# A two-layer graph kernel: the first layer norm of each row goes from VectorE to ScalarE and GpSimd, and two small tensors move to the other end of SBUF

## The edit

For the batches finished inside the loop (all but the last), `o + layernorm(o)` is no longer made by two passes of VectorE and one addition of GpSimd. VectorE makes a shift (minus mean times the inverse deviation), ScalarE writes `t = o * rstd + shift`, GpSimd multiplies `t` by gamma, adds ub to `o`, and one step later adds `t` to `o`. That is done at Z_STEP (5, 7, 9, 11), and the second statistics and the final pass are counted from S_STEP (8, 9, 11, 13). The loads of ub now follow GpSimd's addition, and the four row tiles of a batch are stored after the last of them is made. The last batch keeps the old way. The two small tensors `ident` (512 bytes in each partition) and `half_neg` (4 bytes) are taken from the right end of SBUF, so that everything allocated after them moves by that much.

```diff
-        ident = keep("ident", [P, P], F32)
-        half_neg = keep("half_neg", [P, 1], F32)
         bproj_row = keep("bproj_row", [P, D], F32)
         gamma_row = keep("gamma_row", [P, D], F32)
+
+
+        ident = whole.enter_context(nc.sbuf_tensor("ident", [P, P], F32, side="right"))
+        half_neg = whole.enter_context(nc.sbuf_tensor("half_neg", [P, 1], F32, side="right"))
 ...
-            shift = sb("o_shift", [P, T], F32)
+            shift = sb("o_shift", [P, T, 2], F32)
...
-            LN_STEP = [7, 9, 11, 13]
+
+            Z_STEP = [5, 7, 9, 11]
+            S_STEP = [8, 9, 11, 13]
...
-                return t[:], ub[:]
+                return o[:, n, :], ub[:]
...
+                    def store(b, n):
+                        sp.dma_start(out[b - 1, n * P:(n + 1) * P, :], o[:, n, :]).then_inc(y_stored, 16)
+
                     def finish(b, last=False):
-                        for n in range(T):
-
+                        for n in range(T - 1):
+                            if not last:
+                                sp.wait_ge(ub_added, b * 4 + (n - 3))
+                                load_ub(b, n + 1)
+
+                        for n in range(0 if last else T - 1, T):
                             sp.wait_ge(y_made, b * 4 + (n - 3))
-                            if not last and not (isinstance(b, int) and b == B - 1 and n == T - 1):
-                                load_ub(b + (n + 1) // T, (n + 1) % T)
-                            sp.dma_start(out[b - 1, n * P:(n + 1) * P, :], o[:, n, :]).then_inc(y_stored, 16)
+                            if not last and not (isinstance(b, int) and b == B - 1):
+                                load_ub(b + 1, 0)
+                            for row in range(n if last else 0, n + 1):
+                                store(b, row)
...
-                    def add_ub(b, n):
-                        if isinstance(b, int) and b == B:
-                            pool.wait_ge(last_u_loaded, 64)
-                        else:
-                            pool.wait_ge(u_loaded, b * 64 + 16 * (n - 3))
-                        pool.wait_ge(o_added, b * 4 + (n - 3))
-                        t_row, ub_row = rows_of(b, n)
+                    def add_ub(n):
+
+                        pool.wait_ge(last_u_loaded, 64)
+                        pool.wait_ge(o_added, n + 1)
+                        t_row, ub_row = rows_of(B, n)
                         pool.tensor_tensor(t_row, t_row, ub_row, ALU.add).then_inc(u_added, 1)
+
+                    def scale_and_add(b, n):
+                        pool.wait_ge(z_made, b * 4 + (n - 3))
+                        pool.tensor_tensor(t[:], t[:], gamma_row[:], ALU.mult).then_inc(gamma_done, 1)
+                        pool.wait_ge(u_loaded, b * 64 + 16 * (n - 3))
+                        pool.tensor_tensor(o[:, n, :], o[:, n, :], ub[:], ALU.add).then_inc(ub_added, 1)
+
+                    def add_z(b, n):
+                        pool.wait_ge(gamma_done, b * 4 + (n - 3))
+                        pool.wait_ge(ub_added, b * 4 + (n - 3))
+                        pool.tensor_tensor(o[:, n, :], o[:, n, :], t[:], ALU.add).then_inc(u_added, 1)
 
                     def batch(b, last_part=True, more=True):
                         for k in range(STEPS):
-                            if last_part and row_at(k - 2, LN_STEP) is not None:
-                                power(b, row_at(k - 2, LN_STEP), 1)
+                            if last_part and row_at(k - 1, S_STEP) is not None:
+                                power(b, row_at(k - 1, S_STEP), 1)
                             if k + 1 < STEPS or more:
                                 normalise(b, k + 1)
-                            if last_part and row_at(k - 1, LN_STEP) is not None:
-                                add_ub(b, row_at(k - 1, LN_STEP))
+                            if last_part and row_at(k - 1, Z_STEP) is not None:
+                                add_z(b, row_at(k - 1, Z_STEP))
+                            if last_part and row_at(k, Z_STEP) is not None:
+                                scale_and_add(b, row_at(k, Z_STEP))
                             if last_part and row_at(k, O_STEP) is not None:
                                 power(b, row_at(k, O_STEP), 0)
 
...
+                    def scaled(b, n):
+                        act.wait_ge(shift_made[0], b * 4 + (n - 3))
+                        if not (isinstance(b, int) and b == 1 and n == 0):
+                            act.wait_ge(u_added, b * 4 + (n - 4))
+                        act.activation(t[:], o[:, n, :], ACT.Identity, bias=shift[:, n, 0:1],
+                                       scale=rstd[:, n, 0:1]).then_inc(z_made, 1)
+
                     def result(b, n):
-                        act.wait_ge(shift_made, b * 4 + (n - 3))
-                        act.activation(o[:, n, :], rows_of(b, n)[0], ACT.Identity, bias=shift[:, n:n + 1],
+                        act.wait_ge(shift_made[1], b * 4 + (n - 3))
+                        act.activation(o[:, n, :], rows_of(b, n)[0], ACT.Identity, bias=shift[:, n, 1:2],
                                        scale=rstd[:, n, 1:2]).then_inc(y_made, 1)
 
...
-                            if last_part and row_at(k - 2, LN_STEP) is not None:
-                                result(b, row_at(k - 2, LN_STEP))
+                            if last_part and row_at(k - 1, S_STEP) is not None:
+                                result(b, row_at(k - 1, S_STEP))
+                            if last_part and row_at(k, Z_STEP) is not None:
+                                scaled(b, row_at(k, Z_STEP))
...
-                    def row_shift(b, n):
-                        dve.wait_ge(rstd_made[1], b * 4 + (n - 3))
-                        dve.tensor_scalar(shift[:, n:n + 1], mean_var[:, n, 1, 0:1], rstd[:, n, 1:2], -1.0,
-                                          ALU.mult, ALU.mult).then_inc(shift_made, 1)
+                    def row_shift(b, n, i):
+                        dve.wait_ge(rstd_made[i], b * 4 + (n - 3))
+                        dve.tensor_scalar(shift[:, n, i:i + 1], mean_var[:, n, i, 0:1], rstd[:, n, i:i + 1], -1.0,
+                                          ALU.mult, ALU.mult).then_inc(shift_made[i], 1)
...
-                            if last_part and row_at(k - 2, LN_STEP) is not None:
-                                row_shift(b, row_at(k - 2, LN_STEP))
+                            if last_part and row_at(k - 1, S_STEP) is not None:
+                                row_shift(b, row_at(k - 1, S_STEP), 1)
+                            if last_part and row_at(k, Z_STEP) is not None:
+                                row_shift(b, row_at(k, Z_STEP), 0)
...
-                            if last_part and row_at(k - 1, LN_STEP) is not None:
-                                last_statistics(b, row_at(k - 1, LN_STEP))
-                            if last_part and row_at(k, LN_STEP) is not None:
-                                add_layernorm(b, row_at(k, LN_STEP))
+                            if last_part and row_at(k, S_STEP) is not None:
+                                last_statistics(b, row_at(k, S_STEP))
```

More of the change, by code:

```diff
@@ L580, in graph_layers @@
             rstd_made = [sem(f"o_rstd_made{i}") for i in range(2)]
-            shift_made = sem("o_shift_made")
+            shift_made = [sem(f"o_shift_made{i}") for i in range(2)]
+            z_made = sem("z_made")
+            ub_added = sem("ub_added")
             gamma_done = sem("gamma_done")
+            t_made = sem("t_made")
             o_added = sem("o_added")
@@ L605, in graph_layers @@
             assert sum(FILL) == 48
-            assert LN_STEP[-1] + 2 < STEPS
+            assert S_STEP[-1] + 2 < STEPS
             def rows_of(b, n):
@@ L707, in _ @@
                         if 0 <= i - 1 < T:
-                            add_ub(B, i - 1)
+                            add_ub(i - 1)
                         if 0 <= i - 2 < T:
@@ L990, in first_statistics, with add_layernorm @@
                         statistics(b, n, 0, o[:, n, :])
[L992 to L996, removed]
+                    def add_layernorm(n):
+                        t_row = rows_of(B, n)[0]
                         dve.scalar_tensor_tensor(out=t_row, in0=o[:, n, :], scalar=mean_var[:, n, 0, 0:1],
                                                  in1=gamma_row[:], op0=ALU.subtract, op1=ALU.mult)\
-                            .then_inc(gamma_done, 1)
-                        dve.wait_ge(rstd_made[0], b * 4 + (n - 3))
-                        dve.wait_ge(gamma_done, b * 4 + (n - 3))
+                            .then_inc(t_made, 1)
+                        dve.wait_ge(rstd_made[0], B * 4 + (n - 3))
+                        dve.wait_ge(t_made, n + 1)
                         dve.scalar_tensor_tensor(out=t_row, in0=t_row, scalar=rstd[:, n, 0:1], in1=o[:, n, :],
@@ L1063, in _ @@
                         if 0 <= i - 1 < T:
-                            add_layernorm(B, i - 1)
```

(3 more changed lines are left out.)

## The computation

```python
x = _layernorm(x + (einsum('nm,bmd->bnd', adj, x) @ weight + bias))      # layer 0
# layer 1: masked attention with 8 heads of 64, the mask is adj == 0
qkv = (x @ w_qkv).reshape(b, n, 3, H, hd).transpose(2, 0, 3, 1, 4)
q, k, v = (qkv[0], qkv[1], qkv[2])
attn = jnp.einsum('bhnd,bhmd->bhnm', q, k) * scale
attn = jnp.where(attn_mask[None, None] == 0, -jnp.inf, attn)
attn = jax.nn.softmax(attn, axis=-1)
o = jnp.einsum('bhnm,bhmd->bhnd', attn, v).transpose(0, 2, 1, 3).reshape(b, n, d)
o = o @ w_proj + b_proj
mu = jnp.mean(o, axis=-1, keepdims=True)
var = jnp.mean(jnp.square(o - mu), axis=-1, keepdims=True)
ln = (o - mu) * jax.lax.rsqrt(var + LN_EPS) * ln_gamma + ln_beta
x = _layernorm(x + o + ln)                                               # x here is layer 0's result
```

## The kernel as it stood

| | before |
|---|---|
| median of the timed runs | 3717.84 us |
| the profiled execution's own time, and its span | 3719.2 us, 3717.4 us |
| TensorE busy | 3600.8 us (97%) |
| VectorE busy | 2878.2 us (77%) |
| ScalarE busy | 2140.3 us (58%) |
| GpSimd busy | 1538.6 us (41%) |
| 900 to 1,800 us: TensorE / VectorE / ScalarE / GpSimd busy | 882.89 / 737.00 / 569.16 / 348.02 us |
| 1,800 to 2,700 us: the same | 882.38 / 738.81 / 569.81 / 349.15 us |
| 2,700 to 3,600 us: the same | 881.86 / 738.84 / 568.50 / 349.78 us |
| one batch of 16 steps in the attention stage, from the timeline | 89.8 us, so 5.6 us a step |
| GpSimd's normalisation of the probabilities in a step | 0.24 + 1.34 us |

### Profiler output for the unedited kernel

The page is one execution under the profiler, slowest core; times in us unless marked ns, Lnnn a source line. Parts: engine busy times, 40 slices in busy tenths (PEclk is TensorE's granted clock), DMA queues, the critical chain, the costliest instruction groups (busy, mean ns, idle before and its releaser), DMA issues.

```text
span 3717.4 us, 64437 instructions
## 1 busy us (share of the span) xinstructions
PE 3600.8 (97%) x18960; PEld 2879.1 (77%) x18960; DVE 2878.2 (77%) x6681; ACT 2140.3 (58%) x4505; POOL 1538.6 (41%) x2311
## 2 busy tenths in 40 slices
PE   8999999989999999999999999999999999999996
PEld 6888888867777777777777777777777777777775
DVE  7666666646888888888888888888888888888887
ACT  4343444436666666666666666666666666666664
POOL 4555555522333333334333333333343333333334
PEclk9999999999999999999999999999999999999998
DMA  6555555531111111111111111111111111111110
GB/s 195 178 181 181 181 181 178 175 101 37 56 45 45 45 45 45 45 45 45 45 46 50 45 45 51 45 45 45 51 45 45 47 49 45 45 45 45 47 55 32
DMA packets 344957, 276.18 MB, mean 74 GB/s; under 512 B 13664, under 2 KB 275808, under 8 KB 344928
## 3 DMA queue, kind: packets, MB, share of 16 engines
q1 hardware_dynamic: 344928, 275.83, 24.8%
HBM read 141.56 MB, written 134.22 MB: 74 GB/s over the span
## 4 chain that ended last, share of the span: by engine, by line
PE 34%; issue 21%; POOL 16%; DVE 6%; ACT 1%; POOLq 0%; DVEq 0%
PE bank L789 10%; POOL probs L670 9%; PE bank L807 6%; PE bank L737 5%; PE bank L726 4%; POOL t L686 4%; PE bank L756 4%; PE bank L757 3%; POOL o_rstd L676 2%; DVE o_stats L969 1%; DVE pt_lo L943 1%; PE bank L773 1%; DVE probs L929 1%; POOL probs L667 1%; DVE o L986 1%
## 5 line engine op out<-in xcount | busy, mean ns | idle before, releaser
L843 ACT ACTIVATE probs<-probs,bias_row 128x512 f32<-128x512 f32 x1024 | 730.5, 715 | 643.9 <-DVE bias_row L929 643.9
L943 DVE TENSOR_TENSOR pt_lo<-bank,pt_hi 128x512 fp32r<-128x512 f32 x1024 | 667.5, 683 | 111.7 <-ACT pt_hi L851 102.1
L670 POOL TENSOR_SCALAR probs<-probs,inv_sums 128x480 f32<-128x480 f32 (+1 forms) x1024 | 688.5, 686 | 0.0
L929 DVE CUSTOM_DVE_ANT_0 probs<-bank,mask_bias 128x512 f32<-128x512 f32 x1024 | 661.0, 682 | 0.0
L851 ACT ACTIVATE pt_hi<-bank 128x512 fp32r<-128x512 f32 x1024 | 555.9, 596 | 166.5 <-PE bank L737 162.7
L667 POOL TENSOR_TENSOR probs<-probs,inv_sums 128x32 f32<-128x32 f32 x512 | 123.6, 241 | 1274.7 <-DVE inv_sums L935 1271.0
L737 PE MATMUL bank<-ident,probs 128*128 128x128 f32 x4096 | 535.7, 274 | 17.7 <-POOL probs L670 15.2
L737 PEld LDWEIGHTS bank<-ident,probs 128*128 128x128 f32 x4096 | 480.1, 141 | 90.7 <-POOL probs L670 22.7
L756 PE MATMUL bank<-pt_hi,v 128*128 128x512 f32 x1024 | 414.9, 405 | 37.5 <-DVE pt_lo L943 34.8
L773 PE MATMUL bank<-x_hi,w_hi 128*128 128x512 f32 x1024 | 411.4, 402 | 28.6 <-DVE ot L961 17.2
L773 PE MATMUL bank<-x_hi,w_lo 128*128 128x512 f32 x1024 | 417.3, 407 | 0.0
(11 more groups left out here) (90 smaller groups left out, 7651.7 us busy)
## 6 DMA issues: line engine op xcount, KB each, us to landing
x_in<-in_x_dram SPq DMA_DIRECT2D x32, 1024.0 KB, 5.6
ut_hi<-ut_hi_sb SPq DMA_DIRECT2D x128, 256.0 KB, 3.7
ut_lo<-ut_lo_sb SPq DMA_DIRECT2D x128, 256.0 KB, 3.7
u_beta_rows<-ub SPq DMA_DIRECT2D x32, 1024.0 KB, 4.4
x_hi<-ut_hi SPq DMA_DIRECT2D x128, 256.0 KB, 4.3
x_lo<-ut_lo SPq DMA_DIRECT2D x128, 256.0 KB, 4.6
out_dram<-o SPq DMA_DIRECT2D x128, 256.0 KB, 3.1
ub_row<-u_beta_rows SPq DMA_DIRECT2D x124, 256.0 KB, 2.9
```

The costliest lines, as they stand in the source:

```text
L670: pool.tensor_scalar(probs[:, k % 2, a, cols], probs[:, k % 2, a, cols], inv_sums[:, k % 4, a:a + 1], 0.0, ALU.mult, ALU.add)\
L843: act.activation(probs[:, k % 2, a, :], probs[:, k % 2, a, :], ACT.Exp, bias=bias_row[:, k % 4, a:a + 1], scale=-1.0, accum_out=sums[:, k ...
L929: dve.tensor_tensor_reduce(probs[:, k % 2, a, :], s_bank[k % 2][a][:], mask_bias[:, k % T, :], -SCALE, 3.0e38, ALU.add, ALU.min, bias_row[ ...
L943: dve.tensor_tensor(pt_lo[:, a, :, cols], t_bank[a][:].rearrange("p (m n) -> p m n", m=T), f32(pt_hi[:, a, :, cols]), ALU.subtract).then_i ...
```

## Timing with the edit

Change in run time: -0.17%.

The changed kernel takes 3711.7 us (median, 3709.98 to 3713.26), beside 3718.1 us for the kernel before in the same series: 6.4 us less, a ratio of 0.9983 with a 95% interval of 0.9976 to 0.9990.

What follows compares the result with a forecast made beforehand. The prediction took a nearly full TensorE to set the attention stage's pace, with about 60 us of waits recoverable. Its sum was 3718 - 17 - 3 + 5, about 3703 us, between 3680 and 3722 us.

Steps and rivals of the forecast that it cites:

- The new addresses change no number of passes; I count nothing for them: Moving the two small tensors leaves the number of passes unchanged, so it was given 0 us.
- Without those passes the sum can start about 1.4 us earlier: Step 8: without the second layer norm pass, VectorE's sum ot starts before TensorE needs it, giving back 17 us.
- I take back 5 us: Added ScalarE and GpSimd passes ahead of the next normalisation and, at step 9, the exponentials: 5 us lost.
- The 3 us taken off for the wait for pt_lo: TensorE's wait for pt_lo: little gain expected, 0 to 10 us, with 3 us taken off in the sum.
- The slower case: GpSimd's 2.6 us piece delays probabilities some 0.5 us in all 124 rows, about 3763 us; chance of slower 0.15.

## Review

### Why the prediction was wrong

The main cause of the measured 6.4 us: the new addresses gave 15.6 us (3702.6 us with them alone), and the moved layer norm took 9.4 us of it (3727.5 us with it alone). A gain of 15 us, to 3703 us, had been forecast from the moved layer norm alone. That the direction forecast came out right is luck: the part that it rested on made the kernel slower, and the gain came from the part that was counted as nothing.

In what follows, standing is the time that TensorE takes between two of its blocks of products beyond their undisturbed length; a batch is worked in 16 steps, and 31 batches have the moved layer norm. ot_hi is ScalarE's pass and ot_lo VectorE's pass that make the hi and lo part of the attention output, k_hi and k_lo are the two parts of k, made by ScalarE and VectorE, pt is the turned probabilities and pt_lo VectorE's pass for their lo part. By the timeline the terms of the sum are, for the whole change: -0.92 us a batch (28.5 us) for faster products, -0.37 us (11.5 us) at step 8, where 17 us had been forecast, +0.97 us (30 us) at step 10, where ScalarE and GpSimd together had been given 5 us, and +0.08 us (2.5 us) in the waits for pt_lo, where a gain of 3 us had been forecast. They add up to 7.4 us less, beside the 6.4 us measured.

- **"The new addresses change no number of passes; I count nothing for them": this step failed.** It asked how many passes there are, not how fast they follow each other. TensorE, busy for 98% of the stage, took 2.33 us for ten products of w with x before and 2.27 us after; over four groups of 48 products that is 0.92 us a batch. The products whose two operands were allocated on the same side of the small tensors didn't change. Nothing in the profile before announced it by name, but it could have been seen there: ten products of pt with v, of the same shape, took 2.27 us in the kernel before.
- **"Without those passes the sum can start about 1.4 us earlier": the mechanism was right, the term of 17 us was mis-sized, and the change did not reach it.** With VectorE relieved, TensorE still stood 0.45 us a batch at step 8, where it had been 0.82 us, because ot_lo at step 7 took 1.38 us instead of 0.69 us and ate half of what had been freed. With GpSimd kept from VectorE during ot_lo, that standing fell to 0.01 us at the old addresses, so the term itself is worth 0.81 us a batch, 25 us. It was read as 17 us from the idle time before TensorE's next product, 0.58 us, which is less than what the wait cost from start to start, 0.82 us.
- **"I take back 5 us" for ScalarE and GpSimd: this step failed too, the term was far too small.** The right step was named, step 9 with its two passes of ScalarE, but of the two moved works it was GpSimd's that cost most, by another way than a late probability. GpSimd's passes doubled the duration of VectorE's ot_lo, k_lo came late, and TensorE got a wait of 0.68 us for k_lo that it never had. Of the 0.97 us at step 10, 0.45 us went when GpSimd was made to wait for ot_lo, and 0.52 us stayed. With GpSimd starting behind ot_lo the whole change took 3689.9 us instead of 3711.7 us. The Trainium skill, "SBUF — State Buffer", section "SBUF: two separate sides", says that VectorE with two SBUF inputs and a GpSimd pass that reads SBUF lock each other out for the whole instruction; the trace agrees, with ot_lo at 1.37 us instead of 0.69 us and GpSimd's second pass at 1.74 us instead of 1.29 us.
- **The kernel before showed such a meeting already.** Once a batch GpSimd's small pass for the inverse deviation starts while VectorE is in a layer norm pass that reads two tensors of SBUF. It then took 1.02 us, 31 times, and 0.55 us the other 214 times, counted from 900 to 3,660 us; in the changed kernel, where that pass of VectorE is gone, it never took over 0.57 us. So the price of adding GpSimd passes beside VectorE's could have been suspected (timeline of the kernel before):

```profile
2028.96 0.75 DVE L997 SCALAR_TENSOR_TENSOR t<-o,o_mean_var,gamma_row 128x512 f32<-128x512 f32 x1
2029.11 1.02 POOL L676 TENSOR_TENSOR o_rstd<-o_var_eps,half_neg 128x1 f32<-128x1 f32 x1 [2.52 <-DVE o_var_eps L974]
```

- **What is left for ScalarE.** With the collision away, about 0.5 us of standing at step 10 stays (0.52 us with GpSimd's added wait, 0.48 us with ScalarE's new pass placed behind ot_hi), where the kernel before had none. Counted from the start of TensorE's block in step 9, k_hi starts at 2.95 us in the kernel before and at 3.65 us in every kernel that has ScalarE's additional pass ahead of it, with the collision or without, and k_lo follows directly on it when there is no collision. That ScalarE's pass is the cause is read from these traces; no run took that pass away.
- **The 3 us taken off for the wait for pt_lo came only at the old addresses.** With the layer norm alone these waits fell from 33.0 to 28.5 us, and with the new addresses too they rose to 36.7 us, as TensorE came to them earlier.
- **The slower case, GpSimd's probabilities late in every row, did not come.** From 900 to 3,660 us TensorE waited 7.0 us for them in two waits, beside 5.6 us in two waits before.
- **The two halves together.** The moved layer norm, free of the collision and at the old addresses, took 3703.7 us. So VectorE's relief is worth having, and the kernel as changed hid it under a collision. That this is the 3703 us of the forecast is in part luck: about 25 us came back at step 8 and about 13 us were lost at step 10 (0.41 us a batch), where the forecast had 17 and 5 us.

### What to carry to other kernels

When work is moved from VectorE to GpSimd, list VectorE's instructions that read two tensors of SBUF and run at the same time as the new passes: each meeting can double them or more (0.69 us became 1.37 and 1.65 us here), and a wait that keeps them apart can be worth more than it costs (21.8 us here). Give every such part of a change its own run: two effects of opposite sign, 15.6 and 9.4 us, looked like one of 6.4 us. When TensorE sets the pace, compare the start-to-start spacing of products of one shape; if some go slower, look at the addresses of their two operands, and test a change of addresses by itself, as it can hide under any edit that adds or moves a tensor.

### What the runs showed of the hardware

- Products of 128 x 128 by 128 x 512 in float32r followed each other every 0.233 us when their operands lay on different sides of 516 bytes of small tensors, and every 0.227 us when they didn't, at a granted clock of 1.00 in both. Moving everything alike kept the fast spacing, so the shift between the operands counts; which part of it does (the 512 bytes, or the 4 and their rounding) wasn't tried. That a shift between the operands slows the products is shown, why it does is not.
- VectorE's subtraction of two SBUF tensors (ot_lo) took 0.69 us alone and up to 1.65 us beside GpSimd's addition or multiplication of two SBUF tensors. VectorE's statistics, which read one tensor, kept 0.68 us beside GpSimd's 1.74 us pass, and its subtraction for the lo part of the probabilities (pt_lo), with one operand in PSUM, never took over 693 ns in the kernel before or after.
- With the new addresses alone, shortening TensorE's work by 0.92 us a batch gave only 0.50 us a batch (89.86 to 89.36 us, averages over 28 batches), since its waits for VectorE grew.
